# Graph network on one core: one run over the chunks, tables drawn into the norms, additions on VectorE, GAT spans of 8 groups

### What is the reference?

```python
x = layernorm(x + segment_sum((x @ W)[src] * edge_weight, dst) + b)         # L0

score = exp(clip(sum_per_head(K[src] * Q[dst]) / 4, -5, 5))                  # L1, 8 heads of 16
a = (segment_sum(V[src] * score, dst) / segment_sum(score, dst)) @ Wo + bo
hh = layernorm(x + a) * g1 + b1
t = layernorm(hh + relu(hh @ W1 + c1) @ W2 + c2) * g2 + b2
x = layernorm(x + t)

y = x
for i in range(2):                                                          # L2, GAT, 2 heads of 64
    xs, xd = y @ Wl[i], y @ Wr[i]
    logits = sum_per_head(leaky_relu(xs[src] + xd[dst], 0.2) * att[i])
    alpha = softmax of logits over the edges with the same dst
    y = relu(pairnorm(segment_sum(alpha * xs[src], dst) + bias[i]))
x = layernorm(x + y)

# L3: attention over the edges with biases bq, bk, bv and a softmax by dst
out = layernorm(x + attention(x) @ Wo.T + bo)
```

### Which lines change?

Five things. The three runs between the sums of L1 and the tables of L2 become one `staggered` run, in which the second norm has its own small buffers (`4 + c % 4`) and PSUM buffers are shared by waits. The tables of L1 and of L3 become the last stage of the run of the norm ahead of them. Staging of tables has 3 buffers. The long additions of `bo` and `b2` are on VectorE, ahead of the attention stage. `SPAN` is 8, so each GAT layer has 13 spans instead of 8 and a lag of 12 groups; the masks (`masks`) are made for 64 rows by 13 spans ahead of the last turn of the first edge stage, from `near_dst` in another place.

```diff
-SPAN = 13
+SPAN = 8
+STAGED = 3
...
-        near_dst = rowspace[0:SR, 0:3 * NSPAN * P].bitcast(I32).rearrange("r (n c p) -> r n c p", n=3, c=NSPAN)
+        near_dst = nodebuf[0:SR, 4 * NPAD - 3 * NSPAN * P:].bitcast(I32).rearrange("r (n c p) -> r n c p", n=3, c=NSPAN)
...
-        table_rows = [rowbuf[:, i * 12 * D:(i + 1) * 12 * D].rearrange("p (b w) -> p b w", b=4) for i in range(2)]
+        table_rows = [home.rearrange("p (b w) -> p b w", b=4) for home in
+                      (rowbuf[:, 0:12 * D], rowbuf[:, 12 * D:24 * D], nodebuf[:, 3 * NPAD:3 * NPAD + 12 * D])]
...
@@ GpSimd @@
-            def own_with_bias(n, ln, t):
...
             zero_acc(n_ln[0].z_ready, len(CHUNKS))
-            own_with_bias(0, 0, 0)
+            pool.wait_ge(s_wts, 16 * len(weight_loads))
...
-            for b0, nb in CHUNKS:
-                nc.gpsimd.tensor_tensor(xN[:, b0:b0 + nb, :], xN[:, b0:b0 + nb, :],
-                                        bc_b2[:, :].unsqueeze(1).to_broadcast([P, nb, D]), ALU.add).then_inc(n_ff.xb_ready.sem, 1)
...
@@ ScalarE @@
-            staggered(copy_sums, None, normalise(n_ln[0], xN))
-            staggered(tables(0))
+            staggered(copy_sums, None, normalise(n_ln[0], xN), None, None, tables(0))
...
-            staggered(spread_rden(0), None, None, normalise(n_ln[1], nA), None, None, affine_transposed)
-            staggered(relu_up, transformer_norms)
-            staggered(tables(1))
+            staggered(spread_rden(0), None, None, normalise(n_ln[1], nA), None, affine_transposed, relu_up, transformer_norms,
+                      None, None, tables(1))
...
@@ VectorE @@
+            def own_with_bias(n, t):
+                dve.wait_ge(s_wts, 16 * len(weight_loads))
+                dve.wait_ge(n_tb[t].product_ready.sem, n_tb[t].product_ready.base + NB)
+                V.tensor_tensor(own, xN[:, :, :], bc_bo[n][:, :].unsqueeze(1).to_broadcast([P, NB, D]),
+                                ALU.add).then_inc(n_nm[n].own_ready.sem, 1)
+                dve.wait_ge(n_nm[n].own_ready.sem, n_nm[n].own_ready.base + 1)
...
-            turns(dve, send)
-            masks()
+            turns(dve, send, late=masks)
...
-            staggered(layernorm(n_ln[0], xN), None, None, copy_transposed(n_tr[0]))
-            tables(0)
+            staggered(layernorm(n_ln[0], xN), None, None, in_turn(copy_transposed(n_tr[0]), tables(0)))
+            own_with_bias(0, 0)
+            V.tensor_tensor(xN[:, :, :], xN[:, :, :], bc_b2[:, :].unsqueeze(1).to_broadcast([P, NB, D]), ALU.add).then_inc(s_xb, 1)
             dve.wait_ge(s_zeroed, 1)
             attention(0)
-            staggered(head_sums(0), divide_by_sums(0), None, layernorm(n_ln[1], nA, own, n_nm[0].own_ready))
-            dve.wait_ge(s_wts, 16 * len(weight_loads))
-            dve.wait_ge(n_ln[1].norm_ready.sem, n_ln[1].norm_ready.base + len(CHUNKS))
+            dve.wait_ge(s_xb, 1)
...
-            staggered(transformer_norms, None, copy_transposed(n_tr[2]))
-            tables(1)
+            staggered(head_sums(0), divide_by_sums(0), None, layernorm(n_ln[1], nA, own, n_nm[0].own_ready), None, None, None,
+                      transformer_norms, None, copy_transposed(n_tr[2], 1), tables(1))
...
-            staggered(layernorm(n_ln[2], xN), None, None, copy_transposed(n_tr[3]))
-            biased_tables(3)
+            staggered(layernorm(n_ln[2], xN), None, None, in_turn(copy_transposed(n_tr[3]), biased_tables(3)))
+            own_with_bias(1, 3)
...
@@ TensorE @@
-            staggered(tables(0, by_copied(n_tr[0])))
+                      tables(0, by_copied(n_tr[0])))
...
-                pe.wait_ge(n_ln[1].norm_ready.sem, n_ln[1].norm_ready.base + len(CHUNKS))
                 pe.wait_ge(n_tr[1].copied.sem, n_tr[1].copied.base + c + 1)
+                if c == 0:
+                    pe.wait_ge(n_nm[0].den_copied.sem, n_nm[0].den_copied.base + len(CHUNKS))
...
+                reached(pe, n_ln[1].added, min(len(CHUNKS), c + 5))
...
-            staggered(feed_up, feed_down, None, transposed(n_tr[2], n_ff.norm_ready, xN))
-            staggered(tables(1, by_copied(n_tr[2])))
+            staggered(head_sums(0), divide_by_sums(0), residual(n_ln[1], project(Wo[0]), n_nm[0].scaled, n_ff), None, None,
+                      transposed(n_tr[1], n_ln[1].norm_ready, nA, 0, n_tr[2], 4), feed_up, feed_down, None,
+                      transposed(n_tr[2], n_ff.norm_ready, xN, 1, n_tr[1], -4), tables(1, by_copied(n_tr[2])))
```

More of the change, by code:

```diff
@@ L154, in gnn_program @@
         sources = [nodebuf[:, 4096 + k * G * P:4096 + (k + 1) * G * P].bitcast(I32) for k in range(SLOTS)]
+        near_dst = nodebuf[0:SR, 4 * NPAD - 3 * NSPAN * P:].bitcast(I32).rearrange("r (n c p) -> r n c p", n=3, c=NSPAN)
         zeros = nodebuf[:, 0:NPAD + P]
         agg_rows = [nodebuf[:, k * NPAD:(k + 1) * NPAD].rearrange("p (b f) -> p b f", f=D) for k in range(G)]
[L158 to L162, removed]
+        stats = [sb(f"stats{i}", [P, 4, 6]) for i in range(8)]
+        mv = [sb(f"mv{i}", [P, 4, 2]) for i in range(8)]
+        std = [sb(f"std{i}", [P, 4]) for i in range(8)]
+        rstd = [sb(f"rstd{i}", [P, 4]) for i in range(8)]
+        shift = [sb(f"shift{i}", [P, 4]) for i in range(8)]
         den = sb("den", [P, NB * HEADS])
@@ L237, in shared, with turns @@
             return [namedtuple("Use", space)(**space) for space in spaces]
-        def turns(eng, step, early=None):
+        def turns(eng, step, early=None, late=None):
             for s in range(SLOTS):
@@ L247, in turns @@
                     step(i, s)
+            if late:
+                late()
             for s in range(SLOTS):
@@ L364, in gnn_program @@
         n_ag, = shared("ag", [per_chunk("summed copied")])
-        n_tr = shared("tr", [per_chunk("in_psum copied")] * 4)
-        n_ff, = shared("ff", [{**LN, **per_chunk("gained fed_ready up_ready up_copied scaled xb_ready v_ready stats3_ready var3_ready "
+        n_tr = shared("tr", [per_chunk("in_psum copied")] * 3)
+        n_tr[2:2] = shared("fed_tr", [per_chunk("in_psum copied")])
+        n_ff, = shared("ff", [{**LN, **per_chunk("gained fed_ready up_ready up_copied scaled v_ready stats3_ready var3_ready "
                                                  "std3_ready rstd3_ready coef3_ready")}])
-        STORED = [32 * len(CHUNKS[c::2]) for c in range(2)]
+        STORED = [32 * len(CHUNKS[c::STAGED]) for c in range(STAGED)]
         n_tb = shared("tb", [dict(product_ready=NB, copied=[NB - NB // 2, NB // 2], stored=STORED)] * 4)
@@ L378, in gnn_program @@
         s_b1 = sem("b1_with_c2")
+        s_xb = sem("x_with_b2")
         ctx.enter_context(nc.allow_non_contiguous_dma(reason="small loads at the start: tile ends, per-feature columns"))
@@ L398, in tables_in_dram @@
         def tables_in_dram(eng, t):
-            for c in range(2):
+            for c in range(STAGED):
                 eng.wait_ge(n_tb[t].stored[c].sem, n_tb[t].stored[c].base + STORED[c])
@@ L1137, in block_stats, with coefficients @@
                 last.then_inc(s2.sem, 1)
-            def coefficients(std_ready, s1, s2, n, c, nb):
+            def coefficients(std_ready, s1, s2, n, c, nb, first=0):
+                i = first + c % 4
                 dve.wait_ge(std_ready.sem, std_ready.base + n)
-                V.reciprocal(rstd[c % 4][:, 0:nb], std[c % 4][:, 0:nb]).then_inc(s1.sem, 1)
+                V.reciprocal(rstd[i][:, 0:nb], std[i][:, 0:nb]).then_inc(s1.sem, 1)
                 dve.wait_ge(s1.sem, s1.base + n)
-                V.scalar_tensor_tensor(shift[c % 4][:, 0:nb], mv[c % 4][:, 0:nb, 0], -1.0, rstd[c % 4][:, 0:nb],
+                V.scalar_tensor_tensor(shift[i][:, 0:nb], mv[i][:, 0:nb, 0], -1.0, rstd[i][:, 0:nb],
                                        ALU.mult, ALU.mult).then_inc(s2.sem, 1)
@@ L1148, in zchunk, with in_turn, stage @@
                 return psA[c % 2][:, 0:512].rearrange("p (b f) -> p b f", f=D)
+            def own_with_bias(n, t):
[4 more added lines that the diff above has]
+                dve.wait_ge(n_nm[n].own_ready.sem, n_nm[n].own_ready.base + 1)
+            def in_turn(first, second):
+                def stage(c):
+                    first(c)
+                    second(c)
+                return stage
             def layernorm(ns, z, x=xN, own_ready=None):
@@ L1167, in layernorm, with copy_transposed @@
                 return stage
-            def copy_transposed(ns):
+            def copy_transposed(ns, swap=0):
                 def stage(c):
@@ L1178, in tables, with stage @@
                 ns, width = n_tb[t], table_width(t)
-                for c, (b0, nb) in enumerate(CHUNKS):
-                    reached(dve, ns.stored[c % 2], 32 * (c // 2))
+                def stage(c):
+                    b0, nb = CHUNKS[c]
+                    reached(dve, ns.stored[c % STAGED], 32 * (c // STAGED))
                     for j in range(1, nb, 2):
@@ L1183, in tables, with stage @@
```

(42 more changed lines are left out.)

30 lines of the change are left out of this document (11 added, 19 removed).

### What did one profiled run look like?

One profiled execution on the slowest core, in us unless ns is written; L12 is line 12 of the kernel. 1 busy time (PEld: TensorE's weight loads), 2 busy tenths in 40 slices (PEclk: granted clock), 3 DMA queues, 4 the chain that ended last, 5 costly groups with the idle time before them and its releaser, 6 DMA issues.

```text
span 3498.1 us, 59674 instructions
## 1 busy us (share of the span) xinstructions
PE 2320.5 (66%) x13758; PEld 2015.9 (58%) x13758; DVE 1884.9 (54%) x5521; ACT 1669.5 (48%) x3850; POOL 2356.4 (67%) x2132
## 2 busy tenths in 40 slices
PE   3666666664777777665677777567776756777776
PEld 3555555553566666653566666356666645666665
DVE  2222222222366666753467666346676665766676
ACT  2323232231455556542456665436666553665564
POOL 3888888885477777713777774277777606777773
PEclk8655555556899999977888887788898868999998
DMA  8666666664355555404666663366666405555552
GB/s 224 111 103 104 104 103 107 102 100 96 116 151 152 150 152 152 123 1 128 163 153 152 161 153 81 91 159 160 151 156 158 116 0 173 152 153 150 152 156 79
DMA packets 556699, 450.20 MB, mean 129 GB/s; under 512 B 106582, under 2 KB 475393, under 8 KB 556033
## 3 DMA queue, kind: packets, MB, share of 16 engines
q0 software_dynamic: 126464, 191.83, 27.0%
q1 hardware_dynamic: 430080, 256.66, 26.8%
HBM read 395.37 MB, written 52.38 MB: 128 GB/s over the span
## 4 chain that ended last, share of the span: by engine, by line
POOL 25%; issue 12%; PE 7%; DVE 5%; DMA 4%; ACT 1%; DVEq 0%; POOLq 0%; SPq 0%
POOL nodebuf L591 11%; POOL rowbuf L555 9%; POOL rowbuf L591 5%; DMA nodebuf<-xs_table,src_idx 2%; PE psA L1386 2%; PE psA L1390 2%; PE psQ L1398 1%; DVE nodebuf L1034 1%; DMA xd_table<-rowbuf 1%; DVE msg L1017 1%; PE psQ L1506 1%; DMA rowbuf<-kv_table,idx 1%; DMA rowbuf<-xs_table,src_idx 0%; DVE stats L1132 0%; ACT xN L739 0%
## 5 line engine op out<-in xcount | busy, mean ns | idle before, releaser
L555 POOL DMA_INDIRECT rowbuf<-kv_table,idx x832 | 826.8, 994 | 253.3 <-issue 249.6
L591 POOL DMA_INDIRECT nodebuf<-xs_table,src_idx x608 | 593.1, 975 | 372.2 <-DMA xd_table<-rowbuf 187.4
L568 POOL DMA_INDIRECT agg_table<-rowbuf,place x416 | 659.3, 1585 | 172.9 <-issue 139.5
L1308 PE MATMUL psQ<-winbuf,hotT 128*128 128x128 f32 x2496 | 424.9, 323 | 302.3 <-ACT hotT L655 248.5
L1308 PEld LDWEIGHTS psQ<-winbuf,hotT 128*128 128x128 f32 x2496 | 366.2, 225 | 384.5 <-issue 322.1
L655 ACT COPY hotT<-psT 128x512 f32<-128x512 f32 x312 | 182.9, 586 | 831.8 <-PE psT L1298 810.1
L639 ACT ACTIVATE hot<-iota,dst_rel 128x128 f32<-128x128 f32 x1664 | 526.3, 387 | 13.2 <-PE psQ L1398 12.9
L1326 PE MATMUL psA<-hot,msg 128*128 128x128 f32 x1664 | 355.4, 297 | 150.1 <-DVE msg L979 147.0
L926 DVE TENSOR_TENSOR nodebuf<-nodebuf,psA 128x256 f32 x832 | 349.2, 420 | 54.6 <-PE psA L1328 4.2
L1326 PEld LDWEIGHTS psA<-hot,msg 128*128 128x128 f32 x1664 | 263.6, 199 | 188.5 <-DVE nodebuf L926 142.7
L1386 PE MATMUL psA<-nodebuf,ident 128*128 128x260 f32 x608 | 220.3, 497 | 220.0 <-DMA nodebuf<-xs_table,src_idx 212.3
(11 more groups left out here) (226 smaller groups left out, 4098.7 us busy)
## 6 DMA issues: line engine op xcount, KB each, us to landing
winbuf<-xd_table SPq DMA_DIRECT2D x832, 65.0 KB
winbuf<-q_table SPq DMA_DIRECT2D x832, 64.0 KB
nodebuf<-in_src SPq DMA_DIRECT2D x104, 256.0 KB, 3.7
winbuf<-in_x SPq DMA_DIRECT2D x416, 64.0 KB
prod<-rel_table SPq DMA_DIRECT2D x104, 256.0 KB
score<-rel_table SPq DMA_DIRECT2D x104, 256.0 KB
rowbuf<-kv_table,idx POOLq DMA_INDIRECT x832
nodebuf<-xs_table,src_idx POOLq DMA_INDIRECT x608
```

Source lines behind the costliest of these rows:

```text
L555: pool.indirect_dma_start(out=rows[s][:, k * width:(k + 1) * width], out_offset=None, in_=table, in_offset=bass.IndirectOffsetOnAxis(ap=id ...
L568: pool.indirect_dma_start(out=agg_table[k], out_offset=bass.IndirectOffsetOnAxis(ap=place[s][:, k:k + 1], axis=0), in_=rows[s][:, k * D:(k ...
L591: pool.indirect_dma_start(out=slot[:, k, :], out_offset=None, in_=xs_table[n][:, :], in_offset=bass.IndirectOffsetOnAxis(ap=src_idx[:, G * ...
L1308: last = mm(psQ[par][:, k * D:(k + 1) * D], hotT[par][:, k, :], window[s][:, k, :], start=True, stop=True)
```

### How fast was the old version?

| what | us |
|---|---|
| time before, median of 3 (3493.48 to 3497.96) | 3494.62 |
| the profiled execution, its own time | 3499.89 |
| its span in the trace | 3498.1 |
| GpSimd busy | 2356.4 (67%) |
| TensorE busy | 2320.5 (66%) |
| VectorE busy | 1884.9 (54%) |
| ScalarE busy | 1669.5 (48%) |
| L1 attention: last sum added (1490.2) to the first GAT gather (1617.1) | 127 |
| in it: second norm's chunks on VectorE, 1537.84 to 1588.2; table copies, 1591.3 to 1610 | 50; 19 |
| first GAT layer: first gather (1617.1) to last gather (2150.8) | 534 |

### What was expected?

GpSimd's gathers set the pace in the GAT layers, VectorE's serial norm chain most of the stretch before them; 23 + 24 + 7 + 18 + 3 = 75 us, less 2 us, gives 3422 us against 3494.62, range 3402 to 3445.

### What happened to the run time?

Change in run time: -0.55%.

The changed kernel takes 3475.69 us (median of 8 runs, 3466.88 to 3482.39) against 3494.05 us before (8 runs, 3487.17 to 3500.74). The ratio is 0.9945, with a 95% interval of 0.9932 to 0.9958: 18 us faster, where 72 us were forecast, and outside the range of 3402 to 3445.

The account below looks back on a forecast made before the run.

Parts of the forecast that it names:

- six gains: Whole kernel: 23 us spans, 24 us merged run, 7 us b2, 10 and 8 us tables, 3 us staging; sum 75 us.
- the shorter spans: GAT layers' drain behind the last gather: five fewer groups of about 2.3 us, 11 us, in two layers 23 us.
- the merged run: Between attention sums and GAT tables, a 127 us stretch: one run takes 24 us off.
- The rival: GAT layers: ten added spans cost VectorE 80 us; if it sets the pace, about 3505 us; chance of slower 0.03.
- Two steps: Merged run: second norm starts about 15 us earlier; table copies and stores, 29 us behind its chain, mostly go beside it.
- some more work on VectorE: Merged run, set against its gains: three chunks of the first norm and the copies enter VectorE's order; no separate size.
- tables in the norms: Tables drawn into the norms ahead of attention: 10 us in the first layer and 8 us in the last.
- GpSimd's addition of bo: At 2903.24 us it holds the gathers for 6.92 us, of which some 3 us lie behind the store.
- the third staging buffer: At the second GAT tables: gives 3 us.
- the addition of b2 on VectorE: On GpSimd it stalls VectorE: a 0.69 us product took 8.13 us; the change gives 7 us back.
- longer masks: Cost set against the gains: 2 us taken off the sum.

### Why was the prediction wrong?

The forecast was a sum of six gains, 75 us, with 2 us taken off. The measured gain is 18 us. The sum was right in one of its two largest terms, the shorter spans, and wrong in what it said of the stages between the edge loops, above all in the other large term, the merged run.

**Right: shorter spans shorten the drain.** It was said that the 13 groups of the last span run unhidden behind the last gather, and that 5 fewer save 23 us in two layers. The drains, from a GAT layer's last gather until its sums are done, fell from 63.2 to 49.5 us and from 62.5 to 49.4 us, 26.8 us together. With the spans put back to 13 in the changed kernel, all else kept, they were 60.2 and 60.7 us, so 22 us are the spans' doing and 5 us come from something that no run shows. That kernel took 3491.64 us, as long as the kernel before (ratio 0.9996, 0.9984 to 1.0008). This is the main cause of the measured outcome: the shorter GAT spans alone carry the gain. The rival, that five more spans in each layer make VectorE the pace and cost up to 80 us, did not come true: the gathers of the two GAT layers took 533.5 and 535.3 us from first to last, with spans of 13 groups 532.6 and 533.2 us, while VectorE's busy time was 60.6 us longer for the ten spans (1948.8 against 1888.2 us).

**Wrong: one run over the chunks saves 24 us.** Between L1's attention and the first GAT gather, the two norms, the feed-forward and the GAT tables were put into one run. The stretch from the first norm's first addition to the first GAT gather grew, from 113.9 to 118.8 us. Two steps were right: the second norm started earlier (22.3 us behind the first norm's first addition instead of 34.7), and the tables came partly beside it (the first gather 20.0 us behind the last chunk's opening instead of 32.3). The step that failed is the length of the second norm's own chain, which the sum left as it was but for some more work on VectorE: from its first to its last chunk's opening it took 76.4 us instead of 47.0. The chunks did not keep their distance of about 8 us, because TensorE, which feeds them, stood waiting; waits of TensorE had no term in the sum. The engines' orders were interlocked in two places:

- The tables of a chunk alternate between two buffers of PSUM, where TensorE's products go. ScalarE's copy that frees the first stands in its order behind the current chunk's norm. TensorE stood before the third block of the tables for that copy, three times for 7.7 us (and once for 2.4 us at the end of the run), and only behind it, in its order, came the feed-forward product on which VectorE's next chunk depends. With the tables back in a run of their own, chunks 4 and 5 came 7.4 us apart instead of 14.7.
- The transposes behind the first norm and those behind the last norm shared one pair of PSUM buffers, psT. TensorE waited up to 9.4 us ahead of a transpose of the first norm for VectorE's copy of the last norm's, which VectorE makes at the end of its chunk. With buffers of their own for the last transposes, on top of the tables apart, the distances of 14.4 and 13.6 us fell to 8.0 and 7.9, the stretch from 115.1 to 107.5 us and the kernel from 3466.92 to 3448.93 us (ratio 0.9883 to the kernel before). Of these 18 us the stretch holds 7.6.

Both mended, the stretch is 11.3 us shorter than in the changed kernel and 6.4 us shorter than before: the early start is then worth something. The forecast of 24 us was not reached in this form either, since the tables stand behind the norm again: the first gather comes 33.3 us behind the last chunk's opening. The Trainium skill, in TensorE: Matmul & The Clock Gate, Part 2, section "Step-by-step: what each phase is for", says that matmuls stay in program order and that only weight loads are pulled ahead. The trace agrees: in the 7.7 us that TensorE waited for ScalarE's copy ahead of the third block, from 1556.6 to 1564.3 us, no later product started.

**Wrong: tables in the norms save 10 us in L1 and 8 us in L3.** It was said that the tables, as the last stage of the norm's run, lie beside it, and that GpSimd's addition of bo no longer holds the gathers. From the first sum of L0's tables to the first L1 gather it took 2.9 us longer than before, and the part from the second GAT layer's sums to the first L3 gather was 1.0 us shorter. With the tables in runs of their own the two were 80.2 and 60.6 us, 6.9 and 2.3 us shorter than with the tables drawn in. The timeline of the changed kernel on TensorE, around the first chunks of the L1 tables (transposes, tables, the next chunk's sums, transposes, tables), shows why:

```profile
889.43 0.66 PE L1509 MATMUL psT<-ident,xN 128*128 128x128 f32 x4
892.53 5.49 PE L1522 MATMUL psQ<-Wkvq,nodebuf 128*128 128x384 f32 x8 [2.45 <-DVE nodebuf L1181]
897.81 1.31 PE L1363 MATMUL psA<-ident,nodebuf 128*128 128x128 f32 x8
...
902.18 0.65 PE L1509 MATMUL psT<-ident,xN 128*128 128x128 f32 x4
905.29 4.49 PE L1522 MATMUL psQ<-Wkvq,nodebuf 128*128 128x384 f32 x8 [2.45 <-DVE nodebuf L1181]
```

TensorE idles 2.45 us for VectorE's copy of the transposes and then takes 5.49 us over one chunk of the tables; in the last chunks, where fewer norms are left to do, the same takes 3.2 us. That the copies of its blocks have to wait for the norms on the two copying engines fits this, and was not tested by itself. The sums of the next chunk stand behind both. TensorE is the busiest engine while the sums are made (in the kernel before 28 of 28 us from 860 to 888 us), so whatever is put ahead of them makes them late: the sums of the last chunk were over at 893.7 us before and at 910.4 us in the changed kernel. The tables, over 29.5 us behind them before, are over 20.4 us behind them now, which gives back only part of it. The term had counted what is hidden at the end, and not what is put ahead of the sums in TensorE's order. With the tables apart, the L1 part is 4.0 us and the L3 part 3.3 us shorter than before; GpSimd's addition of bo, taken away, and the third staging buffer are both in that, and no run separates them.

**Half right: the addition of b2 on VectorE gives 7 us back.** It was said that this addition, on GpSimd, held up a VectorE product at the end of L1's attention. The product's 8.13 us became 0.68 us, and the last part of attention, from the last gather to the first norm's first addition, went from 30.8 to 25.1 us (27.0 to 27.5 us in the four other kernels with this addition on VectorE). But the addition now runs beside the first gather, which took 3.52 us instead of 1.02. With the addition alone put back on GpSimd the ratio to the kernel before was 0.9945, the same as with it on VectorE: no net gain could be measured.

**Wrong: 3 us by the third staging buffer.** The rows of a table are staged in three buffers instead of two on their way to DRAM. From the end of the first GAT layer's sums to the first gather of the second it took 37.6 us before, 39.9 us after, and 37.4 to 41.8 us in the other five kernels, which have three buffers too. No gain shows. Why this stage varies by 4 us stays open.

**Right: 2 us off for longer masks.** They take VectorE 16.9 us instead of 12.9 us. The last 37 scatters of L0's edge stage, beside which they are made, took 71.7 us from first to last start, against 69.4 us before and 69.5 us in the changed kernel with spans of 13.

In sum: 27 us from the two drains, 22 of them shown to be the spans'; the merged run and the tables in the norms, forecast at 42 us, came to 7 us lost; the b2 stall moved; and the profiled pair differs by a further 12 us in attention's gathers, which no edit touches.

### What carries over to other kernels?

When stages of one software pipeline are merged into one run, write down each engine's order for one step and look for every wait whose release stands behind another stage in the releasing engine's order; in this kernel a double-buffered stage with copies by two engines, and a PSUM pair shared by two stages, each put such a wait ahead of TensorE's next product. A stage taken from the end of a serial chain and put inside it is hidden only if no engine on the chain has to wait for it. The groups of the last span are paid in full behind the last gather, so the span's length can be chosen by the drain as long as the additional spans fit beside the gathers, as they did here.

### What did the runs show of the hardware?

A VectorE product of two SBUF tensors took 8.13 us beside GpSimd's 7 additions (8.11 us when they were put back on GpSimd), though its record starts 0.22 us ahead of the first of them. The Trainium skill, in SBUF — State Buffer, section "Who interferes with whom", says that a VectorE instruction with two SBUF inputs contends with a GpSimd instruction that reads SBUF; the trace agrees. The Trainium skill, in SBUF — State Buffer, section "SBUF: two separate sides", says that the one that starts first keeps the port pair for its whole instruction and the other is blocked. By the records here the one that began first was held, through six back-to-back instructions of the other engine, none of which took longer than alone (1.25 to 1.27 us). The records do not say when each engine asked for the port. The product ended at 1481.19 us, 0.59 us behind the start of the seventh addition, and that one, a quarter of the size, took 0.90 us where additions of its shape take 0.46 us. The first line is of the view by source line, with the shortest, median and longest duration in ns, the shortest being the seventh's; the second is of the timeline:

```profile
L622 POOL TENSOR_TENSOR xN<-xN,bc_b x7: 896/1256/1274, 1473.3 to 1480.6; 128x512 f32<-128x512 f32 x6, 128x128 f32<-128x128 f32 x1
...
1529.04 0.46 POOL L619 TENSOR_TENSOR nodebuf<-nodebuf,bc_b 128x128 f32<-128x128 f32 x1
```

That fits a product that waited out six additions and then held up the seventh.

GpSimd's gather, an indirect DMA, was held up by a VectorE addition of two SBUF tensors. In the changed kernel it began at 935.37 and ended 0.90 us behind the addition's end (934.50 + 3.49 = 937.99; 935.37 + 3.52 = 938.89). In all five kernels with this addition on VectorE the gather, 2.39 to 3.77 us long, ended 0.89 to 0.90 us behind it. In the kernel with the last norm's transposes in PSUM buffers of their own the two lines are:

```profile
927.78 3.49 DVE L1254 TENSOR_TENSOR xN<-xN,bc_b 128x3200 f32<-128x3200 f32 x1
...
929.77 2.40 POOL L562 DMA_INDIRECT rowbuf<-kv_table,idx  x1 [28.01 <-DMA idx<-src_idx]
```

With no addition beside it the first gather took 1.02 us. This was seen for the long addition of 3.49 us with one operand broadcast; beside the message products of 0.69 us most gathers of attention took 0.95 us.
